# TensorE multiplies the identity into a free bank where it waits, and the first column-norm sums are issued in three parts

## The diff under test

A helper `pe_keep_busy(pe, out, n)` issues n matmuls of the 128x128 identity with itself into a piece of PSUM that nobody reads. It is called in eleven places, 211 products in all: at the start (28), in the feed-forward's turns before the wait for tile 3 (34) and behind the turns (11), in mixing before tiles 0, 1 and 2 (52, 5, 5) and before the mixed tiles (38), in routing before tile 3 (6), behind the turns (5), behind the router product (13) and behind the counting (14). `sum_squares(0)` is cut: matrices 0 to 4 behind projection 9, 5 to 10 behind projection 10, 11 to 15 behind projection 11. On DVE one chained instruction raises a semaphore of its own, `o_used`, for which TensorE waits before it fills bank 4.

```diff
+    def pe_keep_busy(pe, out, n):
+        for _ in range(n):
+            pe.matmul(out, ident[:, :], ident[:, :], start=True, stop=True)
+
     def pe_self(pe):
         pe.wait_ge(sem("ident_ready"), 1)
+        pe_keep_busy(pe, bank[7][:, 0:P], 28)
         for t in range(NT):
...
-    def pe_turn(pe, src, n):
+    def pe_turn(pe, src, n, free, fill):
         for t in range(NT):
+            pe_keep_busy(pe, free, fill[t])
             pe.wait_ge(sem("normed"), NT * n + t + 1)
...
     def pe_ffn(pe):
-        pe_turn(pe, xa, 2)
+        pe_turn(pe, xa, 2, turnbank[:, 0:P], (0, 0, 0, 34))
+        pe_keep_busy(pe, turnbank[:, 0:P], 11)
         pe.wait_ge(sem("turned_copied"), 12)
...
-            link(dve.tensor_tensor(four3(ybuf, t), bank3(4 + t), factor(2, t), ALU.mult))
+            dve.tensor_tensor(four3(ybuf, t), bank3(4 + t), factor(2, t), ALU.mult).then_inc(sem("o_used"), 1)
+            dve.wait_ge(sem("o_used"), t + 1)
...
     def pe_delta(pe):
-        pe_turn(pe, tmp, 3)
+        pe_turn(pe, tmp, 3, bank[3][:, 3 * P:4 * P], (52, 5, 5, 0))
...
-        def sum_squares(i):
+        def sum_squares(i, matrices):
             pe.wait_ge(sem("squares_ready"), i + 1)
-            for m in range(NM):
+            for m in matrices:
...
-            k.then_inc(sem("norms_done"), 1)
+            if matrices[-1] == NM - 1:
+                k.then_inc(sem("norms_done"), 1)
...
-                sum_squares(0)
+            if n >= 9:
+                sum_squares(0, range(0 if n == 9 else 6 * n - 55, 6 * n - 49 if n < 11 else NM))
...
             turn(t, t, lambda m: tile(ema, m), "ema_turned")
+        pe.wait_ge(sem("o_used"), 1)
+        pe_keep_busy(pe, bank[4][:, 0:P], 38)
         for t in range(NT):
             pe.wait_ge(sem("mixed_ready"), t + 1)
...
     def pe_experts(pe):
-        pe_turn(pe, n2, 4)
+        pe_turn(pe, n2, 4, bank[6][:, 0:P], (0, 0, 0, 6))
+        pe_keep_busy(pe, bank[6][:, 0:P], 5)
         pe.wait_ge(sem("turned_copied"), 24)
...
+        pe_keep_busy(pe, bank[6][:, 0:P], 13)
         pe.wait_ge(sem("chosen_ready"), 1)
...
+        pe_keep_busy(pe, bank[6][:, 0:P], 14)
         pe.wait_ge(sem("n2_high"), NT)
```

More of the change, by code:

```diff
@@ L1505, in pe_delta @@
         pe.wait_ge(sem("nT_ready"), NT)
-        sum_squares(1)
+        sum_squares(1, range(NM))
         for l in range(1, len(LEVELS) - 1):
```

## The computation

```python
x = x + xattn(layernorm(x), ctx)     # ctx: 8 x 1601 x 512
x = x + mixing(layernorm(x))
x = x + experts(layernorm(x))

def xattn(x, ctx):                   # 16 heads of 32
    x = layernorm(mha(x, x, x, causal=True) + x, g1, be1)
    x = layernorm(x + mha(x, ctx, ctx), g2, be2)
    ffn = relu(x @ Wf1 + bf1) @ Wf2 + bf2          # 512 -> 2048 -> 512
    return layernorm(x + ffn, g3, be3)

def mixing(x):                       # 4 heads of 128
    q, k, v = (silu(short_conv(x @ W, conv)) for W, conv in ...)
    q, k = silu(q), silu(k)
    o_d = delta_rule_chunkwise(l2norm(q), l2norm(k), v, beta)
    ema_out = ema_rule(v, gamma)
    o = (1 - mix) * o_d + mix * ema_out            # mix, beta, gamma: gates of x
    return rms_norm(o, rms_w) @ Wo

def experts(x):                      # 8 experts, top 2, capacity 80
    top_v, top_i = top_k(x @ Wg + bg, 2)
    slot = cumsum(one_hot(top_i)) ...              # place of each token in its expert
    h = silu(disp @ W1) * (disp @ W2)              # 512 -> 2048
    return combine(h @ W3, softmax(top_v))
```

## Baseline

| | before |
|---|---|
| median of 3 runs | 1625.92 us (1622.41 to 1628.31) |
| the profiled execution: its time, its span | 1628.24 us, 1626.8 us |
| TensorE busy | 1495.2 us (92%) |
| VectorE busy | 907.5 us (56%) |
| ScalarE busy | 668.8 us (41%) |
| GpSimd busy | 256.0 us (16%) |
| mean granted TensorE clock | 0.952 |

### Its profile

The page is one execution under the profiler, slowest core; times in us unless marked ns, Lnnn a source line. Parts: engine busy times, 40 slices in busy tenths (PEclk is TensorE's granted clock), DMA queues, the critical chain, the costliest instruction groups (busy, mean ns, idle before and its releaser), DMA issues.

```text
span 1626.8 us, 28472 instructions
## 1 busy us (share of the span) xinstructions
PE 1495.2 (92%) x12052; PEld 1149.4 (71%) x12052; DVE 907.5 (56%) x1338; ACT 668.8 (41%) x1217; POOL 256.0 (16%) x171
## 2 busy tenths in 40 slices
PE   7799999999999999999988877968997799999998
PEld 3479888877787878778777665853597476666665
DVE  3633423544535354454465435357677478888886
ACT  1424432443444344334345433423321246666664
POOL 1213211110201010211121415020252100000000
PEclk9889999999999999999999987988888789999999
DMA  7013110110101010101111345032000029999992
GB/s 245 2 43 95 59 43 21 43 40 21 43 21 43 21 40 27 37 27 37 40 43 40 105 180 182 1 124 108 1 1 27 0 104 338 345 346 343 344 340 90
DMA packets 86780, 163.15 MB, mean 100 GB/s; under 512 B 4608, under 2 KB 27136, under 8 KB 86144
## 3 DMA queue, kind: packets, MB, share of 16 engines
q1 hardware_dynamic: 86656, 161.34, 28.7%
HBM read 160.28 MB, written 1.05 MB: 99 GB/s over the span
## 4 chain that ended last, share of the span: by engine, by line
PE 86%; DVE 9%; issue 2%; ACT 1%; POOL 1%; DMA 0%; ACTq 0%; DVEq 0%
PE ring L591 18%; PE ring L581 16%; PE ring L1787 8%; PE turnbank L625 6%; PE pv L1811 4%; PE sc L608 3%; PE pv L644 3%; PE sc L1065 3%; PE sc L1452 3%; PE pv L1787 3%; PE pv L1819 2%; PE sc L1475 1%; PE ring L1074 1%; PE pv L653 1%; DVE nm L813 1%
## 5 line engine op out<-in xcount | busy, mean ns | idle before, releaser
L549 POOL TENSOR_TENSOR x_l<-raw,x_h 128x1536 fp32r<-128x1536 f32 (+1 forms) x44 | 158.9, 3613 | 739.5 <-ACT x_h L543 739.5
L1636 DVE TENSOR_TENSOR w_lo<-w_raw,w_hi 128x2048 fp32r<-128x2048 f32 x88 | 200.4, 2284 | 25.1 <-ACT w_hi L1877 25.0
L731 ACT ACTIVATE prob<-sc,nm 128x384 f32<-128x384 f32 (+1 forms) x256 | 153.9, 611 | 119.5 <-DVE nm L818 80.6
L581 PE MATMUL ring<-x_h,wk_h 128*128 128x384 f32 (+1 forms) x512 | 186.5, 364 | 5.4 <-POOL x_l L549 5.4
L591 PE MATMUL ring<-wv_h,x_h 128*128 128x512 f32 (+2 forms) x520 | 191.4, 368 | 0.0
L813 DVE TENSOR_REDUCE nm<-sc 128x2 f32<-128x898 f32 (+1 forms) x128 | 127.9, 1020 | 105.1 <-PE sc L608 105.0
L591 PE MATMUL ring<-wv_h,x_l 128*128 128x512 f32 (+2 forms) x520 | 181.4, 349 | 0.0
L591 PE MATMUL ring<-wv_l,x_h 128*128 128x512 f32 (+2 forms) x520 | 181.1, 348 | 0.0
L581 PE MATMUL ring<-x_h,wk_l 128*128 128x384 f32 (+1 forms) x512 | 177.2, 346 | 0.0
L581 PE MATMUL ring<-x_l,wk_h 128*128 128x384 f32 (+1 forms) x512 | 176.8, 345 | 0.0
L1877 ACT CAST w_hi<-w_raw 128x2048 fp32r<-128x2048 f32 x88 | 167.6, 1907 | 18.4 <-PE pv L1811 15.5
(11 more groups left out here) (450 smaller groups left out, 2643.9 us busy)
## 6 DMA issues: line engine op xcount, KB each, us to landing
w_raw<-in_ew SPq DMA_DIRECT2D x96, 1024.0 KB, 5.5
raw<-in_ctxT SPq DMA_DIRECT2D x33, 768.0 KB, 4.3
raw<-in_ctxT SPq DMA_DIRECT2D x11, 900.0 KB, 4.7
wf<-in_wf SPq DMA_DIRECT2D x2, 4096.0 KB, 19.0
xin<-in_x SPq DMA_DIRECT2D x1, 1024.0 KB, 5.6
w_in<-in_wq SPq DMA_DIRECT2D x1, 1024.0 KB, 7.8
w_in<-in_wk SPq DMA_DIRECT2D x1, 1024.0 KB, 10.1
w_in<-in_wv SPq DMA_DIRECT2D x1, 1024.0 KB, 12.2
```

The costliest lines, as they stand in the source:

```text
L549: pool.tensor_tensor(x_l[x % 3][:, :, 0:w], raw[x % 3][:, :, 0:w], x_h[x % 2][:, :, 0:w].bitcast(F32), ALU.subtract)\
L581: m = pe.matmul(ring[k % 2][:, 0:w], wt[:, c, e:e + P], xt[:, c, 0:w], start=c == 0 and n == 0, stop=c == NC - 1 and n == 2)
L731: act.activation(prob[:, i, 0:WIDTHS[r]], sc[:, i, score_columns(r)], ACT.Exp, bias=nm[:, b % 2, r, h:h + 1], accum_out=psum[:, b % 2, r, ...
L1636: return eng.tensor_tensor(w_lo[n % NSLOT][:, :, :], w_raw[n % NSLOT][:, :, :], w_hi[i % 4][:, :, :].bitcast(F32), ALU.subtract)
```

## Timing with the edit

Run time went down by 1.2%.

The changed kernel takes 1607.82 us (median of 4 runs, 1603.18 to 1608.91) against 1626.44 us for the kernel before on the same chip: a ratio of 0.9883, 95% interval 0.9856 to 0.991, 18.6 us less. A second timing of the same pair gave 1609.88 against 1625.99, ratio 0.989 (0.9867 to 0.9912), 16.1 us less. The prediction said 1611.

What follows compares the result with a forecast made beforehand. TensorE, 86% of the chain, bounds the kernel; half pace behind its waits can be won. 3.1 + 2.7 + 1.8 + 3.0 + 0 + 4.5 = 15.1 us, from 1625.92 to 1611; range 1604 to 1619.

Steps and rivals of the forecast that it cites:

- Start: 28 products before the first tile: transposes and first projections run at full clock; 3.1 us gained, bounds 1.0 and 3.9.
- Feed-forward: 34 and 11 products around its turns: first 24 products run warm, tile 3's turn shortens; 2.7 us, bounds 0.5 and 3.3.
- Mixing's turns: 52, 5 and 5 products: gates run warm if the clock survives, given half a chance; 1.8 us, bounds 0 and 3.4.
- Sums: Three parts around projections 10 and 11: less work ahead of projection 11, about half of it cold; 3.0 us, bounds 1.5 and 4.7.
- Mixed tiles: 38 products before them: fill hidden, clock falls between tiles, output products stay cold; 0 us, up to 2.2.
- Routing: 6, 5, 13 and 14 products: warmer router, counting and gather, two late fills; 4.5 us gained, bounds 1.5 and 8.3.
- all upper bounds but the mixed tiles': Rival that the clock lives everywhere in the changed stretches: near 22 us gained, 1604 us; chance 0.08.

Runs made afterwards that it cites:

- sums only: Kernel before with the sums in three parts and all added product counts zero: 1622.71 us, ratio 0.9997 to the kernel before.
- transposes: Changed kernel with each added product replaced by two transposes of the identity: 1608.91 us, ratio 0.9909 to the kernel before.
- start alone: Kernel before with only the 28 products at the start, sums whole: 1621.43 us, ratio 0.9997 to the kernel before.
- middle alone: Kernel before with only the feed-forward's 34 and 11 and mixing's 52, 5 and 5, sums whole: 1619.11 us, ratio 0.9975.
- routing alone: Kernel before with only routing's 6, 5, 13 and 14 products, sums whole: 1620.51 us, ratio 0.9983 to the kernel before.

## Review

### Why the prediction was right, and where its steps were off

The forecast of 15.1 us off, from 1625.92 to 1611, stands against 18.6 and 16.1 measured. The mechanism is shown in the rows: with 128-column products or transposes in the waits the clock is up behind them and the next instructions run at full pace (gates 3.65 us instead of 6.48). The kernels that have all of them and the sums in three parts are 13 to 20 us faster, while the one with one-column products of the same count keeps 0.50 in these stretches and is 15 to 17 us slower, most of it by late fills.

Two profiles of each kernel say little about the size of a term, since the clock falls at other places in each. But all fourteen profiles of this record can be cut at the same instructions, and in each stretch several kernels share the same instructions. Mean length in us (number of profiles; the kernel with one-column products is left out, and those with other counts in a stretch are left out there):

| stretch | without its change | with it | less | foretold |
|---|---|---|---|---|
| start | 94.33 (5) | 91.56 (8) | 2.8 | 3.1 |
| feed-forward, turns included | 117.95 (5) | 115.36 (8) | 2.6 | 2.7 |
| mixing's turns and gates | 15.67 (5) | 13.78 (6) | 1.9 | 1.8 |
| projections and sums | 54.46 (6) | 50.25 (7) | 4.2 | 3.0 |
| mixed tiles and output product | 42.40 (7) | 42.25 (4) | 0.15 | 0 |
| routing | 29.83 (5) | 25.00 (7) | 4.8 | 4.5 |

Together 16.4 us, against 15.1 foretold. The profiled runs aren't a fair sample, though: five of the eight with full-width products at the start were the fastest run of their kernel, and both profiles of before lie in the upper half of its runs.

**Start**: the fill ended 0.5 to 0.7 us before the first tile in three profiles and 0.1 to 0.7 us after it in five, but the projections began at 13.8 to 13.9 us and took 14.00 in all eight profiles that have the 28, so the clock did not drop between fill and projections in any.

**Feed-forward**: the sum is right by two errors that cancel. The 34 ended 0.3 to 1.0 us before tile 3 in every profile that has them at full width; I had them 0.6 late. The first 24 products took 5.74 us, not 5.44, and one of the two profiles of before had 7.4 and not 8.20 for them, so less than 2.8 us came back.

**Mixing's turns**: 1.8 foretold, 3.1 in the table of two pairs, and the larger number is luck. I gave the clock half a chance. Of six profiles with the counts 52, 5 and 5, the gates took 3.65 us in three, 5.4 in one and some 6.5 in two. The term is right as a mean.

**Sums**: 3.0 foretold, 4.4 in the two pairs; the term that was most mis-sized. The light piece ahead of projection 11 lost the clock as I expected, later than before (5.25 us for projection 11 instead of 6.55, against 3.5 warm). Between the two first profiles, 1.3 us come from this warmer projection 11, 2.6 from the sums in front of it (4.05 to 1.43), and 0.6 from projections 9 and 10 (8.76 to 7.17, less five sums). The last part I had left out: in the first profile of before the clock fell behind projection 8. It is not shown to be a gain of the sums. Projection 9 was slowed (5.2 to 5.4 us) in five of the six profiles with the sums in one piece, and also in two with the three parts (sums only, transposes); these two gained 2.8 us in this stretch, which is what I foretold. It ran at full pace (3.7) in the five profiles with three parts and warm gates, which gained 4.4 or more, and in the one-column kernel. So the surplus over the forecast depends on where the clock's changes fall, and no kernel here shows that the three parts move them.

**Mixed tiles**: 0 foretold; the kernel without the 38 is as fast. The windows show why: 1.00 through the fill, then 3.5 us of work in 8.5, and 0.50 for the output product.

**Routing**: 4.5 foretold, 6.5 and 4.0 in the two profiles. The fill of 13 was late in both, by 1.2 us in the first; that of 14 was just in time in one (0.22 us of wait) and late in the other. The router took 3.82 and 4.36 instead of 6.99.

**The rivals' prices**: all upper bounds but the mixed tiles' make 23.6 us and not the 22 that I wrote, 1602 and not 1604.

**What stays open.** The segments add up, the separately timed parts don't. Sums alone, start alone, middle alone and routing alone multiply to 0.9952 (0.9997 x 0.9997 x 0.9975 x 0.9983), all fills with the sums in one piece give 0.9954, and the whole is 0.9883 and 0.989. Part of this is not a like comparison. The parts were timed beside a kernel before of 1621.85 and 1622.38 us, the whole beside one of 1626.44 and 1625.99. The nearest kernel to the whole in a group of the parts, the one with transposes, has 0.9909 (0.988 to 0.9938). Another part is which runs were profiled. Both profiles of before (1628.24 and 1626.64 us) lie in the upper half of its 82 runs, 38 of which are under 1623, so segments read against them look better than against a typical run (median 1623.83), by 3 to 4 us. The profile of the sums-only kernel is 2.7 us shorter than the second of before, as its projections' stretch is, the others cancelling out; its 12 runs, within 3 us of each other, are nevertheless no faster than before's. What the runs of before under 1623 do differently is not on record, since none of them was profiled. Whether the places of the clock's changes in different stages of one execution go together, so that a saving in one stage is paid back in another, is left unsettled. What is measured is the whole.

### What to carry to other kernels

If TensorE waits some us before a stretch that it bounds, look at the pace of the first instructions behind the wait; when they run at half pace, throwaway products of full width in the wait can win that back, and their count must fit the wait at the pace that they will really have. Fill the gaps up to the heavy work: a fill followed by a light stretch bought nothing at the mixed tiles, and nothing at the gates in two of six profiles behind mixing's turns. Judge such a change by segments of several profiles and by ratios of many runs, since the same binary moves by more than a single part is worth.

### What the runs showed of the hardware that I had not expected

- A busy engine at the low clock: 31.9 busy us of 34.1 in the stretch with the one-column products of the feed-forward's wait, and a granted clock of 0.50 throughout.
- An identity times an identity, nearly all zeros, raises the clock as the kernel's own data do, and so do transposes.
- The clock column reads 1.00 from the first microsecond, while at the start of the kernel before 16 transposes take 3.66 us, and behind a fill 2.19 or 1.91: ahead of the first recorded change it can't be trusted, the pace can.
- With the same binary the clock's falls and rises lie at other places in each profile, and routing took 23.4 us in one and 26.2 in the other.
